# A decoder layer on one Trainium2 core: another order of the attention iteration, and three reads in place of two for each stack of keys or queries

**Trace summary.** The page is one execution under the profiler, slowest core; times in us unless marked ns, Lnnn a source line. Parts: engine busy times, 40 slices in busy tenths (PEclk is TensorE's granted clock), DMA queues, the critical chain, the costliest instruction groups (busy, mean ns, idle before and its releaser), DMA issues.

```text
span 601.1 us, 9842 instructions
## 1 busy us (share of the span) xinstructions
PE 475.4 (79%) x3986; PEld 264.5 (44%) x3986; DVE 364.4 (61%) x620; ACT 300.8 (50%) x300; POOL 280.6 (47%) x153
## 2 busy tenths in 40 slices
PE   2678987593069899999995888898889999966777
PEld 2356733241035455555552455454444544435433
DVE  5776366673016676676663566687557676767436
ACT  2644224200057556677664577767762641455433
POOL 4030115332037778988886367666773534220000
PEclk9899989797569899999999899999999999997699
DMA  8623264322210111111114022222229110000015
GB/s 327 226 89 99 73 216 152 121 69 71 80 34 11 37 34 41 37 45 46 45 38 130 12 89 91 89 89 89 78 101 332 53 36 17 1 2 1 19 52 213
DMA packets 20424, 50.83 MB, mean 85 GB/s; under 512 B 4248, under 2 KB 9496, under 8 KB 19096
## 3 DMA queue, kind: packets, MB, share of 16 engines
q1 hardware_dynamic: 19080, 41.69, 20.3%
q10 hardware_dynamic: 1296, 8.45, 4.1%
HBM read 40.57 MB, written 9.44 MB: 83 GB/s over the span
## 4 chain that ended last, share of the span: by engine, by line
PE 40%; DVE 16%; ACT 15%; DMA 13%; issue 12%; POOL 2%; SPq 1%; ACTq 0%; DVEq 0%; POOLq 0%
ACT s1reg L510 8%; PE ps L1263 8%; PE ps L1129 6%; PE ps L1191 4%; PE ps L1210 4%; PE ps L1398 4%; DMA qstack<-mrow 4%; DMA rope_scratch<-s1reg 3%; PE ps L1355 3%; PE ps L1171 3%; DVE stat L706 3%; DVE mt L762 2%; DMA qstack<-rope_scratch 2%; PE ps L1157 2%; DMA s1reg<-in_weights 2%
## 5 line engine op out<-in xcount | busy, mean ns | idle before, releaser
L762 DVE TENSOR_REDUCE mt<-ps 128x1 f32<-128x512 f32 (+3 forms) x176 | 107.2, 637 | 118.7 <-PE ps L1173 118.1
L510 ACT ACTIVATE s1reg<-ps 128x1280 f32<-128x1280 f32 x64 | 78.7, 1229 | 67.5 <-PE ps L1193 66.7
L1129 PE MATMUL ps<-xT,wqx 128*128 128x512 f16 x384 | 98.0, 393 | 7.1 <-DVE s1reg L753 7.1
L1191 PE MATMUL ps<-qstack,kreg 98*128 98x512 f16 (+3 forms) x256 | 59.3, 309 | 54.0 <-DMA qstack<-mrow 28.5
L1263 PE MATMUL ps<-wo_reg,xT 128*128 128x512 f16 x384 | 93.1, 383 | 7.8 <-DVE wqx L790 6.9
L1171 PE MATMUL ps<-kreg,qstack 96*128 96x512 f16 (+3 forms) x256 | 67.2, 309 | 10.3 <-DMA qstack<-rope_scratch 6.5
L1059 POOL TENSOR_TENSOR s1reg<-s1reg 128x1280 f16<-128x1280 f32 x19 | 49.8, 2629 | 33.8 <-ACT s1reg L516 33.8
L1191 PEld LDWEIGHTS ps<-qstack,kreg 98*128 98x128 f16 x256 | 25.5, 100 | 82.0 <-ACT s1reg L510 33.9
L1129 PEld LDWEIGHTS ps<-xT,wqx 128*128 128x128 f16 x384 | 36.2, 101 | 47.1 <-issue 14.0
L1263 PEld LDWEIGHTS ps<-wo_reg,xT 128*128 128x128 f16 x384 | 35.7, 98 | 46.1 <-DVE wqx L790 7.1
L1059 POOL TENSOR_TENSOR wkv<-s1reg,wkv 128x1280 f16<-128x1280 f32 x18 | 46.9, 2615 | 19.3 <-ACT wkv L516 19.3
(11 more groups left out here) (128 smaller groups left out, 939.5 us busy)
## 6 DMA issues: line engine op xcount, KB each, us to landing
s1reg<-in_weights ACTq DMA_DIRECT2D x8, 1024.0 KB, 6.2
s1reg<-in_ctx SPq DMA_DIRECT2D x16, 512.0 KB, 4.7
rope_scratch<-s1reg SPq DMA_DIRECT2D x40, 128.0 KB, 2.5
qstack<-in_x SPq DMA_DIRECT2D x8, 512.0 KB, 5.4
qstack<-rope_scratch SPq DMA_DIRECT2D x16, 256.0 KB
s1reg<-in_x SPq DMA_DIRECT2D x16, 256.0 KB, 3.1
out<-s1reg SPq DMA_DIRECT2D x7, 512.0 KB, 2.7
s1reg<-in_L_ffn_weight SPq DMA_DIRECT2D x5, 512.0 KB, 5.8
```

Of the source, the lines that this page charges most:

```text
L510: nc.scalar.activation(ebuf[:, j % 2, :], st_ps[:, 0:SCORES], ACT.Exp, scale=EXP_SCALE, bias=P_LOG_SCALE).then_inc(e_done, 1)
L762: nc.vector.reduce_max(mt[:, G % 2, heads[0]:heads[-1] + 1, qt:qt + 1], ps[:, 3 + n % 2, 0:w * len(heads)].rearrange("p (h n) -> p h n", n ...
L1129: last = mm(out_ap, w(ws, k), xT[:, xs, KT * b + k, :], start=(k == 0 and n == 0), stop=(k == KT - 1 and n == 2))
L1191: mm(st_ps[:, SEG[k]:SEG[k] + n], kstack[0:ST_ROWS, one(G), P * k:P * k + P], qstack[0:ST_ROWS, one(slot + j), P * k:T], start=True, stop= ...
```

**Starting point.**

| | before |
|---|---|
| device time, median of 3 runs | 604.18 us (604.08 to 607.48) |
| the profiled execution's own time | 602.86 us |
| its span | 601.1 us |
| PE busy | 475.4 us, 79% |
| DVE busy | 364.4 us, 61% |
| ACT busy | 300.8 us, 50% |
| POOL busy | 280.6 us, 47% |
| mean granted clock of PE | 0.936 |

**Computes.**

```python
# _L0_attn_ref: 32 query heads, 8 key/value heads, 32 wide
q = _apply_rope(q, cos, sin)
k = _apply_rope(k, cos, sin)
k_h = jnp.repeat(k, GROUP_SIZE, axis=1)
v_h = jnp.repeat(v, GROUP_SIZE, axis=1)
scores = jnp.einsum('bhqd,bhkd->bhqk', q, k_h) / math.sqrt(HEAD_DIM)
scores = jnp.where(causal[None, None], jnp.finfo(scores.dtype).min, scores)
attn = jax.nn.softmax(scores, axis=-1)
ctx = jnp.einsum('bhqk,bhkd->bhqd', attn, v_h)
return ctx.transpose(0, 2, 1, 3).reshape(b, t, D_OUT) @ Wo
# the layer
x = x + _L0_attn_ref(_layernorm(x), ...)
x = x + _L0_xattn_ref(_layernorm(x), ctx_4096, ...)
x = x + _L0_ffn_ref(_layernorm(x), ...)
```

**Patch.** Each stack is read by three transfers of 32 rows instead of one of 64 rows, whose source has a leading dimension of two, and one of 32; the semaphore counts follow. The first maxima are sent ahead of scratch write 10. In the iteration the denominators come behind the first score units and the numerators behind unit 2; the transpose of the maxima comes behind the fourth pass, with fillers and score units spread anew; VectorE's `heads_norm` is split so that the inverses of the sums are made ahead of the numerators, and ScalarE's `ot_high` moves ahead of the fourth exponential.

```diff
-            def from_scratch(n, to, slot, pair):
+            def from_scratch(n, to, slot, parts):
                 sp.wait_ge(scr_written[n % 2], 32 * (n // 2 + 1))
                 if n >= 2:
-                    sp.wait_ge(stack_ready[n % 2], 32 * (n // 2))
-                sp.dma_start(to[0:2 * DH, slot:slot + HG, :], pair).then_inc(stack_ready[n % 2], 16)
+                    sp.wait_ge(stack_ready[n % 2], 48 * (n // 2))
+                for part, hl in enumerate(parts):
+                    sp.dma_start(to[DH * part:DH * part + DH, slot:slot + HG, :], scr[n, :, hl, :, :]).then_inc(stack_ready[n % 2], 16)
 
             def k_stack(n):
-                from_scratch(n, kstack, HG * n, scr[n, :, 0:1, :, :].rearrange("r s h t -> s r (h t)").broadcast_to([2, DH, HG * T]))
-                sp.dma_start(kstack[2 * DH:QK_ROWS, HG * n:HG * n + HG, :], scr[n, :, 1, :, :]).then_inc(stack_ready[n % 2], 16)
+                from_scratch(n, kstack, HG * n, (0, 0, 1))
 
             def q_stack(n):
-                slot = (n - 4) % KV * HG
-                from_scratch(n, qstack, slot, scr[n, :, :, :, :].rearrange("r s h t -> s r (h t)"))
-                sp.dma_start(qstack[2 * DH:QK_ROWS, slot:slot + HG, :], scr[n, :, 0, :, :]).then_inc(stack_ready[n % 2], 16)
+                from_scratch(n, qstack, (n - 4) % KV * HG, (0, 1, 0))
...
-            to_scratch(10)
-            q_stack(10)
             maxima(0)
-            to_scratch(11)
-            q_stack(11)
+            for n in range(10, 12):
+                to_scratch(n)
+                q_stack(n)
...
@@ scalar
                 exp(G, 2)
                 p_high(G, 2)
+                if G:
+                    ot_high(G - 1)
                 exp(G, 3)
                 p_high(G, 3)
-                if G:
-                    ot_high(G - 1)
...
@@ vector
-            def heads_norm(G):
+            def sums_inverse(G):
                 dve.wait_ge(den_done, G + 1)
...
+
+            def heads_norm(G):
                 dve.wait_ge(pv_done, G + 1)
...
-                maxes(G, 0, 2)
                 if g >= 2:
                     ctx(g * 2 - 3, 1)
-                maxes(G, 2, 6)
+                maxes(G, 0, 2)
+                if G:
+                    sums_inverse(G - 1)
+                maxes(G, 2, 3)
                 if G:
                     heads_norm(G - 1)
-                maxes(G, 6, 8)
+                maxes(G, 3, 6)
                 if G < NG - 1:
                     split_max(G + 1)
+                maxes(G, 6, 7)
                 if g >= 1:
                     dve.wait_ge(st_done, G * 4)
                     ctx(g * 2 - 2, 0)
-                maxes(G, 8, 11)
+                maxes(G, 7, 11)
...
+            sums_inverse(NG - 1)
             heads_norm(NG - 1)
@@ tensor
-                    pe.wait_ge(stack_ready[G % 2], 32 * (G // 2 + 3))
+                    pe.wait_ge(stack_ready[G % 2], 48 * (G // 2 + 3))
...
                 scores_t(G, slot, 0)
                 score_units(G, 0, 2)
+                if G:
+                    values(G - 1, False)
                 scores_t(G, slot, 1)
                 filler(G, 0)
-                score_units(G, 2, 4)
-                filler(G, 1)
+                score_units(G, 2, 3)
+                if G:
+                    values(G - 1, True)
+                score_units(G, 3, 4)
                 scores_t(G, slot, 2)
                 score_units(G, 4, 5)
-                if G:
-                    values(G - 1, False)
+                filler(G, 1)
+                score_units(G, 5, 6)
+                filler(G, 2)
                 scores_t(G, slot, 3)
-                score_units(G, 5, 6)
-                if G:
-                    values(G - 1, True)
-                score_units(G, 6, 7)
-                filler(G, 2)
-                score_units(G, 7, 8)
-                filler(G, 3)
                 if G < NG - 1:
                     max_transpose(G + 1)
-                filler(G, 4)
-                score_units(G, 8, 9)
-                filler(G, 5)
-                score_units(G, 9, 10)
+                for i in range(3, 6):
+                    filler(G, i)
+                    score_units(G, i + 3, i + 4)
                 filler(G, 6)
+                score_units(G, 9, 11)
                 filler(G, 7)
-                score_units(G, 10, 11)
```

**Forecast.** The prediction took TensorE's standstill for the first maxima, behind slow stack reads, and TensorE's work within the iterations as the bounds. Savings of 29 + 20 + 3 = 52 us gave 552 us, between 533 and 575.

**Effect.** Faster: a run takes 11.4% less time than it did.

The kernel after takes 536.2 us (median of 4 runs, 534.91 to 537.04) against 604.13 us before: a ratio of 0.8862, 95% interval 0.8826 to 0.8898, or 68 us less. The forecast was 552 us, between 533 and 575.

A forecast was written before the change was run, and what follows sets the result against it.

The forecast's parts named there:

- The hole ahead of the first iteration: Ahead of iteration one, TensorE's 25.3 us standstill nearly goes, with most of the first scores' 6.5 us stack wait: 29 us.
- The place of the first maxima: On SyncE's queue, the first maxima go out one stack earlier, at about 151.5 us, alone worth 9 us.
- The waits inside the iterations: Denominators fill the gap behind pass 0, fillers that behind pass 2: 20 of 25.3 us gone, plus 3.2 us for maxima.
- The way to slower: Early denominators wait for GpSimd's low-part pass in 15 iterations, 2.6 us each, 39 us; reads stay slow: 634 us; slower 0.03.

**Why the prediction was right, and where its sum was short.**

**Main cause.** The kernel went from 604.1 to 536.2 us because two things went: a read of 64 rows, whose source had a leading dimension of two, that held up SyncE's DMA queue (alone some 40 us), and TensorE's waits for exponentials in the iterations, with nothing else to do (the new order alone, some 29 us). With the three reads alone the kernel took 564.58 us against 605.1, with the new order of the iteration alone 575.78, with the earlier send of the first maxima alone 596.16.

**The hole ahead of the first iteration: right.** The prediction laid TensorE's standstill of 25.3 us to stack reads that run on two of sixteen engines, from a DMA share of 0.1 in the trace. With the scratch laid out so that the same 64 rows are read with one leading dimension of 64, still in one transfer, a stack took 4.5 us instead of 9 and the kernel 538.4 us; reads that kept the leading dimension of two in that run kept the share of 0.1. With the old reads put back into the kernel after it took 565.6, and a wait of 16.6 us for the first maxima was back. The size was a little short: a stack was forecast at 5 to 6 us and took 4.1, 29 us in all were forecast, and the first transposed scores started 34.3 us earlier, at 133.8 instead of 168.1 us. The wait of 25.3 us went whole, that for the first stack fell from 6.5 to 2.4 us, and waits of the projections for the rotation from 7.1 to 4.4; the last was not in the sum. These make 32.1 us. The remaining 2 us go unassigned; the start differed by up to 5 us (168.1 and 172.9) between profiled runs with the same queue and reads.

**The place of the first maxima: right.** It was priced at one stack, 9 us, and alone it gave 605.1 - 596.2 = 8.9 us. The parts do not add up, since this gain is part of the same hole: once the reads are fast, both parts on the queue gave 561.77 us beside 564.58 for the reads alone.

**The waits inside the iterations: mechanism right, the sum too small.** The forecast was that early value products and fillers take 20 of the 25.3 us of waits for the exponential and 3.2 us of those for later maxima, 23 us. The iterations became 33.7 us shorter (283.4 to 249.7 us): TensorE's idle time fell by 28.0 us and its busy time for the same matmuls by 5.7 us. The waits for the exponential went down to 2.1 us, 23.2 less. The waits for later maxima, 3.2 us, went whole. With the value products back at their old places, and the steps of VectorE and ScalarE that go with them, the waits for the exponential were 17.2 us and the kernel took 566.02, so it is the value products that fill the gap; the fillers, which the prediction named beside them, do not do it alone. Which of the steps that moved with the products counts was not tried one by one.

**What the sum left out.** TensorE's wait of 6.9 us for the addition of the residual at the start of iteration 9 was in the profile and not priced. The residual's load stood on the same queue behind a slow read; with both queue changes and the old iteration that wait was 0.7 us, with the new iteration and the slow reads 4.2 us. The reads alone made the iterations 7.9 us shorter without touching their order. Nor were the new waits for GpSimd in the sum: TensorE waited 7.0 us for it in the iterations, where it had waited 1.5, which takes back most of what the residual gave. The 5.7 us of shorter busy time were not in it either. The clock need not be their cause: an iteration in the middle, at a granted clock of 1.00 in both kernels, went from 15.13 to 14.76 us busy, which over sixteen iterations would be 5.9 us, while the mean clock of the iterations went from 0.97 to 0.98. The profile models the ends of matmuls, and what the difference is stays open.

**The way to slower did not happen, by half a microsecond.** It was that early denominators wait for GpSimd's last low-part pass in every iteration. In the middle of the kernel after that pass ended at 210.53 us and the denominators started at 211.07. With another operation of 1.16 us put ahead of that pass, the value products waited for GpSimd in fifteen places instead of two, and the kernel took 539.12 us, where it had taken 535.45 without (ratios to the kernel before 0.894 and 0.884). The risk was real, and the price of 2.6 us for each iteration too high: a delay on GpSimd reaches TensorE only less the slack, here 0.5 us.

**What to carry to other kernels.**

Where a DMA's share stays at a small fraction for long, look at the leading dimension of its access pattern before its size: with reads that lead with 32 rows a stack's turn on the queue took 4.1 us, with one that leads with 64 it took 4.5, and with one that leads with 2 it took 9, and what stood behind it on the queue paid. Price a queue by who stands behind it, small transfers that an engine waits for (here two of 4 KB, the maxima) and late loads included. Work that needs nothing of the waiting engine belongs into the gap where that engine's result is awaited; then ask how much slack its own producer has left, since the next step may use it up.

**What had not been expected of the hardware.**

In the kernel after, TensorE had no idle time in an iteration from the middle (14.76 us busy in 14.76), at a granted clock of 1.00, while GpSimd was busy for 13.86 us of it; in the kernel before such an iteration took 16.56 us, with TensorE busy for 15.13 and GpSimd for 13.81. A run that took 2 us off TensorE's wait for GpSimd behind the last iteration gained nothing (536.91 us), as the next product then waited 3.0 us instead of 0.9 for VectorE.
